# Attention maxima: from their two tiles into the query operand directly, instead of through a DRAM buffer

### What is the reference?

```python
def _mha(x, w_qkv, b_qkv, w_ao, b_ao, n_head):
    B, T, C = x.shape
    hd = C // n_head
    qkv = x @ w_qkv + b_qkv
    q, k, v = jnp.split(qkv, 3, axis=-1)
    q = _rope(q.reshape(B, T, n_head, hd)).transpose(0, 2, 1, 3)
    k = _rope(k.reshape(B, T, n_head, hd)).transpose(0, 2, 1, 3)
    v = v.reshape(B, T, n_head, hd).transpose(0, 2, 1, 3)
    attn = jnp.einsum('bhqd,bhkd->bhqk', q, k) * (1.0 / np.sqrt(hd))
    attn = jax.nn.softmax(attn, axis=-1)
    out = jnp.einsum('bhqk,bhkd->bhqd', attn, v)
    out = out.transpose(0, 2, 1, 3).reshape(B, T, C)
    return out @ w_ao + b_ao
...
h = _rmsnorm(x, g1) * (1.0 + scale1[:, None, :]) + shift1[:, None, :]
x = x + _mha(h, w_qkv, b_qkv, w_ao, b_ao, n_head)
h = _rmsnorm(x, g2) * (1.0 + scale2[:, None, :]) + shift2[:, None, :]
x = x + _ffn(h, w_fc, b_fc, w_fo, b_fo)
```

### Which lines change?

The two tiles m_hi and m_lo (16 rows of 128 each) are copied by one transfer each into their row of the query operand, in place of a store to DRAM by each and one load of both rows. SyncE's queue no longer waits for the landing of the stores, VectorE waits for the landing of the new transfers before it writes the tiles again, and TensorE waits for both transfers (32 counts in place of 16).

```diff
--- before.py
+++ after.py
@@ -632,10 +632,10 @@
     pair_in = [m.sem(f"pair_in{i}") for i in range(3)]
     names = ("st_done", "p_ready", "pv_done", "max_ps", "max_done", "mneg_ready", "mT_ps", "mhi_ready",
              "mlo_ready", "o_read", "d_ps", "d_read", "recip", "o_stored", "pool_added", "ones_ready",
-             "m_out", "d_out", "dcol_in", "r_out")
+             "d_out", "dcol_in", "r_out")
     (st_done, p_ready, pv_done, max_ps, max_done, mneg_ready, mT_ps, mhi_ready,
      mlo_ready, o_read, d_ps, d_read, recip, o_stored, pool_added, ones_ready,
-     m_out, d_out, dcol_in, r_out) = (m.sem(n) for n in names)
+     d_out, dcol_in, r_out) = (m.sem(n) for n in names)
     ITEMS = GH * SUB * 4
     STEPS = GH * NK
     ORDER, TURN = ("smsmsmms", "msmsmsms"), 10
@@ -681,9 +681,7 @@
         i, qslot = n % 2, n % 4
         for row, (src, ready, credit) in enumerate(((m_hi, mhi_ready, 0), (m_lo, mlo_ready, 1))):
             sp.wait_ge(ready, n + 1 + credit)
-            sp.dma_start(scratch["m"][i, row].rearrange("(r p) -> r p", p=P), f32(src[:])).then_inc(m_out, 16)
-        sp.wait_ge(m_out, 32 * (n + 1))
-        sp.dma_start(f32(qs[qslot][KR:QR, :, :]).rearrange("r h n -> r (h n)"), scratch["m"][i]).then_inc(m_in[i], 16)
+            sp.dma_start(f32(qs[qslot][KR + row:KR + row + 1, :, :]).rearrange("o h (s p) -> o (h s) p", p=P), f32(src[:])).then_inc(m_in[i], 16)
 
     def first_loads(sp, tile):
 
@@ -765,7 +763,7 @@
     def split_max(dve, n, turned):
         dve.wait_ge(mT_ps, n + 1)
         if n:
-            dve.wait_ge(m_out, 32 * n)
+            dve.wait_ge(m_in[(n - 1) % 2], 32 * ((n - 1) // 2 + 1))
         dve.tensor_copy(m_hi[:], turned).then_inc(mhi_ready, 1)
         dve.wait_ge(mhi_ready, n + 1)
         dve.tensor_tensor(m_lo[:], turned, f32(m_hi[:]), ALU.subtract).then_inc(mlo_ready, 1)
@@ -1005,7 +1003,7 @@
         stage_a["finished"](pe)
         pe.wait_ge(ones_ready, 1)
         pe.wait_ge(max_done, ITEMS * 2 + AHEAD)
-        pe.wait_ge(m_in[0], 16)
+        pe.wait_ge(m_in[0], 32)
         for h in range(LEAD):
             scores(0, h)
         for u in range(UNITS):
@@ -1020,7 +1018,7 @@
                 for what in ORDER[kt % 2]:
                     if what == "s":
                         if i == STEPS and u + 1 < UNITS:
-                            pe.wait_ge(m_in[(u + 1) % 2], 16 * ((u + 1) // 2 + 1))
+                            pe.wait_ge(m_in[(u + 1) % 2], 32 * ((u + 1) // 2 + 1))
                             if (u + 1) % NJ == 0:
                                 pe.wait_ge(ones_ready, 2)
                         if i < STEPS:
@@ -1623,7 +1621,7 @@
     scratch = {}
     for name, shape in (("qk_hi", (2, NG, P, T)), ("qk_lo", (2, NG, P, T)), ("v", (NG, P, NK, P)), ("o", (NG, P, T)),
                         ("h_hi", (NG, P, T)), ("h_lo", (NG, P, T)),
-                        ("y1", (NB, T, D)), ("m", (2, 2, GH * TB)), ("ao_hi", (P, KT * D)), ("ao_lo", (P, KT * D)), ("d", (GH, TB)), ("r", (NG, GH, T))):
+                        ("y1", (NB, T, D)), ("ao_hi", (P, KT * D)), ("ao_lo", (P, KT * D)), ("d", (GH, TB)), ("r", (NG, GH, T))):
         scratch[name] = nc.dram_tensor(f"scratch_{name}", shape, F32, kind="Internal").ap()
     with ExitStack() as whole:
         m = Memory(nc, whole, "keep")
```

### What does the profiler show before the change?

One profiled execution on the slowest core, in us unless ns is written; L12 is line 12 of the kernel. 1 busy time (PEld: TensorE's weight loads), 2 busy tenths in 40 slices (PEclk: granted clock), 3 DMA queues, 4 the chain that ended last, 5 costly groups with the idle time before them and its releaser, 6 DMA issues.

```text
span 3140.0 us, 39622 instructions
## 1 busy us (share of the span) xinstructions
PE 3031.8 (97%) x14977; PEld 2046.3 (65%) x14977; DVE 1873.2 (60%) x2970; ACT 1548.1 (49%) x2837; POOL 1699.5 (54%) x718
## 2 busy tenths in 40 slices
PE   7989899999999999999999998799999999999999
PEld 5777655555555555555555453588888888888887
DVE  4668688888888888888888784633333333222222
ACT  4433377777777777777777676332223232111111
POOL 4654488888888888888888786421222200000000
PEclk8999999999999999999999998899999999999999
DMA  6665499998999989999898897332222201221110
GB/s 242 223 184 158 136 202 196 191 208 182 202 196 194 208 182 202 195 194 205 185 203 191 193 209 153 110 108 81 81 81 81 74 30 32 81 81 54 54 54 27
DMA packets 172325, 460.07 MB, mean 147 GB/s; under 512 B 24020, under 2 KB 57896, under 8 KB 140200
## 3 DMA queue, kind: packets, MB, share of 16 engines
q0 software_dynamic: 32256, 234.90, 37.1%
q1 hardware_dynamic: 139352, 221.60, 23.6%
q10 hardware_dynamic: 528, 1.05, 0.1%
HBM read 141.86 MB, written 80.74 MB: 71 GB/s over the span
## 4 chain that ended last, share of the span: by engine, by line
PE 77%; DMA 7%; issue 7%; DVE 4%; POOL 4%; ACT 1%; SPq 1%; POOLq 0%; DVEq 0%; ACTq 0%
PE b_s L1002 15%; PE b_o L1050 13%; PE b_m L986 13%; PE e_g L1569 11%; PE e_a L1569 11%; PE e_y L1580 10%; DMA b_qs<-scratch_m 3%; DMA scratch_m<-b_m_lo 3%; PE e_p L1514 3%; POOL a_q_lo L366 2%; POOL a_yq L359 1%; PE b_s L969 1%; DVE b_mpart L934 1%; DVE e_oa_f L1414 1%; DVE e_h_lo L1393 0%
## 5 line engine op out<-in xcount | busy, mean ns | idle before, releaser
L934 DVE TENSOR_REDUCE b_mpart<-b_m 128x1 f32<-128x512 f32 x1960 | 1198.0, 681 | 284.2 <-PE b_m L986 284.2
L881 ACT ACTIVATE b_pt<-b_s 128x512 f32<-128x512 f32 x1824 | 972.0, 600 | 344.9 <-PE b_s L1002 338.5
L895 POOL TENSOR_TENSOR b_acc<-b_acc,b_pt 128x2048 f32<-128x2048 f32 x200 | 971.7, 4858 | 4.5 <-DMA b_pt<-b_pt 0.4
L1002 PE MATMUL b_s<-b_qs,b_ks 98*128 98x512 f32 x2048 | 850.5, 417 | 34.5 <-DMA b_qs<-scratch_m 13.4
L986 PE MATMUL b_m<-b_ks,b_qs 96*128 96x512 f32 x1960 | 756.0, 406 | 0.0
L1002 PEld LDWEIGHTS b_s<-b_qs,b_ks 98*128 98x128 f32 x2048 | 389.3, 190 | 349.7 <-issue 192.4
L986 PEld LDWEIGHTS b_m<-b_ks,b_qs 96*128 96x128 f32 x1960 | 372.1, 190 | 131.3 <-DVE b_mpart L934 57.9
L1050 PE MATMUL b_o<-b_pt,b_vg 128*32 128x512 f32 x3648 | 448.4, 604 | 0.0
L1449 DVE SCALAR_TENSOR_TENSOR e_u_lo_f<-e_a,keep_chan,e_u_lo_f 128x512 f32<-128x512 f32 x128 | 96.0, 750 | 543.5 <-PE e_a L1569 543.4
L1569 PE MATMUL e_g<-e_h_hi,e_w 128*128 128x512 f32 x1024 | 338.8, 392 | 17.9 <-DVE e_w L1397 9.8
L1569 PE MATMUL e_a<-e_h_hi,e_w 128*128 128x512 f32 x1024 | 338.0, 391 | 0.0
(11 more groups left out here) (152 smaller groups left out, 3341.2 us busy)
## 6 DMA issues: line engine op xcount, KB each, us to landing
b_pt<-b_pt POOLq DMA_DIRECT2D x175, 1024.0 KB, 8.6
b_pt<-b_pt_last POOLq DMA_DIRECT2D x25, 1024.0 KB, 8.4
b_pt_last<-b_pt POOLq DMA_DIRECT2D x24, 1024.0 KB, 8.9
scratch_qk_hi<-a_q_hi SPq DMA_DIRECT2D x64, 256.0 KB
scratch_qk_lo<-a_q_lo SPq DMA_DIRECT2D x64, 256.0 KB
b_qs<-scratch_qk_hi SPq DMA_DIRECT2D x64, 256.0 KB, 6.2
b_ks<-scratch_qk_hi SPq DMA_DIRECT2D x28, 512.0 KB, 5.7
scratch_v<-a_vsb SPq DMA_DIRECT2D x32, 256.0 KB, 2.7
```

The lines of the kernel that those rows point to most:

```text
L881: act.activation(tile(u, kt)[:, h, :], ps_s[:, score_place(i) % LEAD, :], ACT.Exp, scale=SCALE).then_inc(p_ready, 1)
L895: pool.tensor_tensor(acc[u % 2][:], acc[u % 2][:], tile(u, 2 * n + 3), ALU.add).then_inc(pool_added, 1)
L934: dve.tensor_reduce(mpart[n % 2][:, i // 4, i % 4:i % 4 + 1], ps_m[:, at, :], AX.X, ALU.max).then_inc(max_done, 1)
L1002: pe.matmul(ps_s[:, place % LEAD, :], ks[n // NJ % 2][0:QR, h, kt * P:(kt + 1) * P], qs[n % 4][0:QR, h, :], start=True, stop=True).then_in ...
```

### How long did it take before?

| what | before |
|---|---|
| time, median of 3 runs (lowest, highest) | 3148.76 us (3147.24, 3157.14) |
| the profiled execution: time, span | 3142.0 us, 3140.0 us |
| TensorE matmuls busy | 3031.8 us, 97% of the span |
| VectorE, ScalarE, GpSimd busy | 60%, 49%, 54% |
| mean granted TensorE clock | 0.984 |
| attention stage, first to last score matmul | 377.7 to 1961.6 us |
| stores of the maxima, issue to landing, least / median / most | 3.6 / 5.0 / 10.0 us |
| 16 products with the values (L1050) in an undisturbed stretch, in the chain | 1.85 us |
| granted clock from 1789 to 1796, 1796 to 1800, 1800 to 1804, 1804 to 1810 us | 0.85, 0.50, 0.90, 1.00 |

### What was predicted before the run?

TensorE was taken to bound the kernel, feeling only the end of the maxima's way. Waits 10.7 us, clock 2 us and start 2.8 us sum to 15.5 us, plus about 1 us: 3148.8 - 16.5 = 3132 us, range 3123 to 3144.

### What happened to the run time?

Change in run time: -0.33%.

| | before | after |
|---|---|---|
| time, median of 8 runs each | 3148.61 us (3143.36 to 3157.14) | 3139.07 us (3132.23 to 3141.88) |
| the profiled execution: time, span | 3142.0, 3140.0 us | 3138.6, 3136.6 us |
| TensorE matmuls busy | 3031.8 us | 3034.5 us |
| mean granted clock | 0.984 | 0.983 |

The ratio of after to before is 0.9967, with an interval from 0.9956 to 0.9978: 9.5 us less by the medians. The two profiled executions lie only 3.4 us apart: the one of the kernel before (3142.0 us) was shorter than all eight of its timed runs, by 6.6 us against their median. So the size of the gain isn't to be read from this one pair.

What follows compares the result with a forecast made beforehand.

Steps and rivals of the forecast that it cites:

- the short waits between units: Hand-overs in the attention stage: TensorE's waits of about 0.6 us each for the row load go, 6.9 us in all.
- the one long wait: Longest hand-over wait, 6.5 us: one hop as slow as the store still leaves 2.7 us, so 3.8 us go.
- delays that show as no idle time: Delays too small to show as TensorE idle time: about 1 us less.
- The start of the stage: Attention stage start: without SyncE's queue wait, value stores and first score matmul come about 2.8 us earlier.
- 2 us of full clock: Sixteen products behind the long stall, at halved clock (3.1 us against 1.85 us): a shorter stall gives an estimated 2 us back.
- The strongest risk: Single-partition transfer lands 2 us too late in most of 31 hand-overs, clock falls behind each: 3206 us; slower given 0.05.

### Why was the prediction right in direction and too large in size?

I forecast 3132 us, a gain of 16.5 us, with a range from 3123 to 3144 us; the kernel took 3139.07 us, a gain of 9.5 us. The range held the time and the direction was right. The sum was 7 us too large, in two of its terms: the short waits between units, which were rightly read and priced too high, and the one long wait, whose cause I had wrong.

**Main cause of the measured gain.** Between units TensorE waited for the two rows of maxima, because they went through DRAM in two transfers one after the other, 12.7 us from issue to landing in an ordinary hand-over. One direct transfer lands after 5.8 us (median), and the twelve short waits, 0.6 us on average and 1.0 us at most, are gone. Between the first and the 28th of the attention stage's 32 stores of denominators (one for each unit) the lead over the kernel before grew from 1.7 to 8.0 us in the two profiled executions, so 6.3 us came from these hand-overs there. To price them without the long wait, four large loads were moved behind the maxima in SyncE's queue, which takes that wait out of the kernels before and after (3136.19 and 3128.96 us, 7.2 us apart). Of these 7.2 us, going direct in units 1 to 31 brought 3.7 us with unit 0 through DRAM and 5.3 us with it direct. The forecast had 6.9 us for these waits and 1 us for delays that show as no idle time. The mechanism was right; the size, 7.9 us, was about 3 us too large.

**The start of the stage.** I said that SyncE's value stores, and with them the first score matmul, would come 2.8 us earlier, since they no longer stand behind a wait for the landing of the first maxima. They came 2.6 us earlier (370.95 us against 373.56 us) and the first score matmul 2.1 us. In the time this was 1.9 to 3.6 us, by two pairs of kernels that differ in unit 0 alone. The step was right within what can be resolved. In the trace the first sixteen products with the values began only 1.1 us earlier (385.11 against 386.19 us). That the slow clock took the rest back is argued and not shown; the granted clock was near half from 378 to 385 us in both kernels, the first row being of the kernel before and the second of the kernel after (window; TensorE, its weight loads, VectorE, ScalarE, GpSimd, each with its count; clock; DMA share; GB/s):

```profile
378.00:385.00 7.00, 5.80 (x15) 4.09 (x15) 2.93 (x5) 5.26 (x9) 5.04 (x1) 0.55 0.72 222
```
```profile
378.00:385.00 7.00, 6.63 (x16) 4.98 (x16) 4.73 (x8) 5.10 (x10) 6.97 (x1) 0.54 0.82 229
```

**The step that missed: the one long wait.** It was 6.5 us before. I took it to be one slow store of maxima and one load behind it, struck the load out and left 2.7 us, so 3.8 us and 2 us of full clock were to come back. I had looked at the last two links of the chain only. The link ahead of them is another transfer, the 8 KB store of denominators, for whose landing SyncE's queue waits before it issues the maxima. It landed 11.6 us after its issue before the change and 18.2 us after it, behind four loads of 256 KB in the same queue, which fetch reciprocals for the last stage. A shorter way for the maxima doesn't shorten that landing, and in the profiled execution of the changed kernel TensorE waited 8.2 us. With the four loads issued behind the maxima instead, the same store landed after 5.2 us and the wait was gone, while the DMA engines stayed as busy (share 1.01 against 1.04). The Trainium skill, "DMA: Bandwidth & Descriptors", section "Queues, rings and completion order", says that on each DMA engine the descriptors of a queue are consumed in the order of the ring; the landing of 18.2 us behind the loads and of 5.2 us without them agrees.

What this term gave can be told by medians only roughly. Moving the loads, and with them the whole long wait out, made the kernel before 8.7 us faster (3136.19 against 3144.89 us) and the changed kernel 6.3 us (ratios to the kernel before of 0.9967 and 0.9947), so the change had taken about 2.4 us off the wait and its slow clock, where I forecast 5.8 us. The whole gain of 9.5 us less the 7.2 us without the wait says the same, 2.3 us. Each of these ratios is uncertain by 0.0011 to 0.0015, 3.5 to 5 us, so that the term was small is likely and not shown. In the profiled pair the wait grew, but the landing differs from execution to execution: in the kernel with units 1 to 31 alone direct it took 12.4 us and the wait 2.9 us, close to my 2.7 us.

**The scatter.** The length of that wait changes from run to run: it was 8.2, 2.9 and 0 us in three traces in which the maxima went direct and the four loads stood ahead. With the loads ahead, eight runs of the changed kernel spread over 9.7 us; with them moved, four runs spread over 1.6 us. So the size of the measured gain depends on how that wait falls, which one profile can't tell. Why one landing takes 11 us and another 18 us behind the same loads stays open.

**What stays open.** In the pair of traces 2.5 us more were lost between 1933.8 and 2039.3 us, where the kernel passes to the last stage. There TensorE is idle several times and its granted clock falls to half and back. From 1900 to 2045 us the mean clock was 0.88 in both kernels, and where its low stretches lie against the work differs from trace to trace. With the loads moved in both kernels, the changed one lost 2.1 us of its lead in the same passage. No run isolates this.

**The strongest risk.** A direct transfer into one partition slower than both old ones, at 3206 us, didn't come about: the slowest of 32 landed after 9.0 us, against 12.7 us for the two in the ordinary hand-over that I had looked at.

### What carries over to other kernels?

When a wait ends on a transfer, follow the chain back past the transfer to what held up its issue: if that is another transfer's landing in the same queue, shortening the last link leaves that landing in place, and what comes back depends on how long it takes. Price a rare long wait apart from the many short ones, since it may have another cause. Keep large loads for a later stage behind the small hand-overs of the present one in the queue; here that alone was worth 8.7 us for the kernel before, about as much as the change itself.

### What did the runs show of the hardware that was not expected?

An 8 KB store landed after 4.8, 5.2, 5.4 and 6.0 us in four kernels that issue four loads of 256 KB later, and after 11.2, 11.6, 12.4 and 18.2 us in four that issue them ahead of it in the same queue. The busy share of the 16 DMA engines was about 1.0 either way (1.01 beside the 5.2 us, 1.04 beside the 18.2 us).

A long wait of TensorE costs more than its length. Behind the 8.2 us wait, sixteen products took 2.90 us in place of 1.85 us, and in the trace of the kernel after the slow clock and its return are seen in three rows of the same columns as above:

```profile
1789.00:1796.00 7.00, 6.45 (x26) 3.03 (x27) 3.12 (x6) 2.37 (x5) 0.71 (x2) 0.63 0.44 93
1796.00:1800.00 4.00, 4.00 (x25) 2.24 (x27) 4.00 (x8) 4.00 (x9) 4.00 (x2) 1.00 1.05 221
1800.00:1804.00 4.00, 4.00 (x25) 2.60 (x18) 2.89 (x5) 2.59 (x5) 3.86 (x2) 1.00 0.56 143
```

TensorE had been idle from 1781.3 to 1789.5 us. In the first of the rows its matmuls ran busily and the granted clock was 0.63 on average, between its levels of 1.2 and 2.4 GHz, and from 1796 us on it was full again. The Trainium skill, "TensorE: Matmul & The Clock Gate", section "Part 1: The HAM clock gate (the "warmup" mystery)", says that the throttled state is the default and that activity releases it; the trace agrees. The short waits, 1.0 us at most, in the kernel before left the clock at full speed: there was no fall between 395 and 1789 us.
